# Fetching each expert tile's W1 and biases by DMA into a ring of four, in place of keeping all experts on chip and copying with ScalarE

## The edit

`near_sb` and the loads that filled it in the first part (W1, b1, b2 of each expert: 24 DMA issues) are gone. The host lays W1, b1 and b2 of an expert side by side, a row of 644 floats (2,576 bytes) for each partition. SyncE now waits for `expert_ready`, reads the expert of a tile into a register and fetches that expert's block of 330 KB into one of four `near` buffers. The first four fetches are issued ahead of the wait for the scatters; then come eight pages, then page and block in turn. A block beyond the fourth waits until TensorE, ScalarE and VectorE are done with the block four tiles back. ScalarE's copy is removed, and of the four ReLUs of a tile ScalarE now does three and VectorE one; the semaphore for ScalarE's part comes after the third W1 matmul.

```diff
@@ -87,7 +87,7 @@
 
 
 def decoder_kernel(nc, x_tok, x_t, x_scale, ctx_t, mask, attn_kt, attn_v, wq, wq_swap, wk, wk_swap, wv, wo, bo,
-                   router_w, router_b, w1, b1, w2, b2, consts, out):
+                   router_w, router_b, near_w, w2, consts, out):
     with ExitStack() as ctx:
         def sb(name, shape, dt=F32):
             return ctx.enter_context(nc.sbuf_tensor(name, shape, dt))
@@ -188,8 +188,7 @@
         expert_of = sb("expert_of", [P, FT], I32)
 
 
-        near_sb = sb("near_sb", [P, E * NEAR])
-        near = [sb(f"near{n}", [P, NEAR]) for n in range(2)]
+        near = [sb(f"near{n}", [P, NEAR]) for n in range(RING)]
         w2_sb = sb("w2_sb", [P, E * FB * D])
         xs = [sb(f"xs{n}", [P, ROW]) for n in range(FT)]
         xst = [sb(f"xst{n}", [P, P]) for n in range(2)]
@@ -226,8 +225,8 @@
         ps_vl = psum("ps_vl", [P, BANK])
         ps_v = ps_vl[:, 0:D]
         ps_log = ps_vl[:, D:D + E]
-        ps_ha = [ps_s[:, 0:F // 2], ps_pt[:, 0:F // 2]]
-        ps_hb = [ps_bt[:, 0:F // 2], ps_bt[:, BANK:BANK + F // 2]]
+        ps_ha = [ps_s[:, 0:F - P], ps_pt[:, 0:F - P]]
+        ps_hb = [ps_bt[:, 0:P], ps_bt[:, BANK:BANK + P]]
         ps_xs = [ps_p[:, 0:P], ps_vl[:, 0:P]]
         ps_y = [ps_sc[:, 0:D], ps_sc[:, BANK:BANK + D]]
@@ -259,7 +258,7 @@
         htb_copied = sem("htb_copied")
         y_ready = sem("y_ready")
         xb_ready = sem("xb_ready")
-        near_copied = sem("near_copied")
+        near_in = [sem(f"near_in{n}") for n in range(RING)]
         r3_ready = sem("r3_ready")
         st3_ready = sem("st3_ready")
         var3_ready = sem("var3_ready")
@@ -351,10 +350,6 @@
 
             def load_expert(e):
 
-                cols = e * NEAR
-                load(near_sb[:, cols:cols + F], w1[:, bass.ts(e, F)], weights_in)
-                load(near_sb[:, cols + F:cols + F + FB], b1[:, bass.ts(e, FB)], weights_in)
-                load(near_sb[:, cols + F + FB:cols + NEAR], b2[:, bass.ts(e, D)].to_broadcast([P, D]), weights_in)
                 load(w2_sb[:, bass.ts(e, FB * D)], w2[:, bass.ts(e, FB * D)], weights_in)
 
             def slot(a, p, q, r, w, c):
@@ -388,13 +383,32 @@
             load(cst[:, C_COS:], consts[:, C_COS:], consts_in)
             pipeline(slot)
 
+            def load_page(j):
+                sp.dma_start(xs[j][:, :], pages[j * P:(j + 1) * P, :]).then_inc(xs_in[j], 16)
+
+            def load_near(j):
+                if j >= RING:
+                    sp.wait_ge(h_ready, 2 * (j - RING) + 2)
+                    sp.wait_ge(hta_copied, j - RING + 1)
+                    sp.wait_ge(htb_copied, j - RING + 1)
+                    sp.wait_ge(xb_ready, j - RING + 1)
+                expert = sp.value_load(expert_of[0:1, j:j + 1], min_val=0, max_val=E - 1)
+                sp.dma_start(near[j % RING][:, :], near_w[bass.ds(expert * P, P), :]).then_inc(near_in[j % RING], 16)
+
+            sp.wait_ge(expert_ready, 1)
+            for j in range(RING):
+                load_near(j)
             sp.wait_ge(scattered, NT * 16)
-            for j in range(FT):
-                sp.dma_start(xs[j][:, :], pages[j * P:(j + 1) * P, :]).then_inc(xs_in[j], 16)
+            for j in range(2 * RING):
+                load_page(j)
+            for j in range(RING, FT):
+                if j + RING < FT:
+                    load_page(j + RING)
+                load_near(j)
 
         CONSTS = 3 * 16
         PROJ = 9 * 16
-        WEIGHTS = E * 4 * 16
+        WEIGHTS = E * 16
         SETUP = 5
 
         @block.tensor
@@ -593,16 +607,15 @@
                     nc.tensor.transpose(ps_xs[x.place % 2], xs[x.index][:, 0:D], ident).then_inc(xst_ready, 1)
                 if h:
 
-                    pe.wait_ge(near_copied, h.done)
+                    pe.wait_ge(near_in[h.place], h.landed)
                     pe.wait_ge(xst_copied, h.done)
                     wait_before(pe, hta_copied, h, 2)
                     wait_before(pe, htb_copied, h, 2)
                     for f in range(FB):
-                        into = (ps_ha if f < FB // 2 else ps_hb)[h.place % 2]
-                        mm = nc.tensor.matmul(into[:, (f % 2) * P:(f % 2 + 1) * P],
-                                              near[h.place % 2][:, f * P:(f + 1) * P], xst[h.place % 2][:, :],
+                        into = ps_ha[h.place % 2][:, f * P:(f + 1) * P] if f < FB - 1 else ps_hb[h.place % 2]
+                        mm = nc.tensor.matmul(into, near[h.place][:, f * P:(f + 1) * P], xst[h.place % 2][:, :],
                                               start=True, stop=True)
-                        if f % 2 == 1:
+                        if f >= FB - 2:
                             mm.then_inc(h_ready, 1)
                 if y:
                     expert = pe_expert.pop(y.index)
@@ -721,24 +734,15 @@
                     if x.index >= 2:
                         act.wait_ge(h_ready, 2 * (x.index - 1))
                     nc.scalar.copy(xst[x.place % 2][:, :], ps_xs[x.place % 2]).then_inc(xst_copied, 1)
-                if x:
-
-                    expert = act_expert.pop(x.index)
-                    wait_before(act, hta_copied, x, 2)
-                    wait_before(act, htb_copied, x, 2)
-                    wait_before(act, xb_ready, x, 2)
-                    nc.scalar.copy(near[x.place % 2][:, :], near_sb[:, bass.ts(expert, NEAR)]
-                                   ).then_inc(near_copied, 1)
                 if h:
                     act.wait_ge(h_ready, h.index * 2 + 1)
                     wait_before(act, y_ready, h, 2)
-                    for f in range(FB // 2):
+                    act.wait_ge(near_in[h.place], h.landed)
+                    for f in range(FB - 1):
                         cols = slice(f * P, (f + 1) * P)
                         relu = nc.scalar.activation(ht_sb[h.place % 2][:, cols], ps_ha[h.place % 2][:, cols], ACT.Relu,
-                                                    bias=near[h.place % 2][:, F + f:F + f + 1])
+                                                    bias=near[h.place][:, F + f:F + f + 1])
                     relu.then_inc(hta_copied, 1)
-                if x and x.done < FT:
-                    act_expert[x.done] = act.value_load(expert_of[0:1, x.done:x.done + 1], min_val=0, max_val=E - 1)
                 if done:
                     act.wait_ge(var3_ready, done.done)
                     wait_before(act, rstd3_ready, done, 2)
@@ -751,9 +755,6 @@
             pipeline(slot)
             exp_logits(NB - 1)
             nc.scalar.activation(std3[0][:, :], eps[:, :], ACT.Sqrt)
-            act.wait_ge(expert_ready, 1)
-            act.wait_ge(weights_in, WEIGHTS)
-            act_expert = {0: act.value_load(expert_of[0:1, 0:1], min_val=0, max_val=E - 1)}
             expert_pipeline(act, expert_slot)
 
         @block.vector
@@ -1002,17 +1003,15 @@
             def expert_slot(x, h, y, done):
                 if h:
 
-                    dve.wait_ge(near_copied, h.done)
+                    dve.wait_ge(near_in[h.place], h.landed)
                     dve.wait_ge(h_ready, h.index * 2 + 2)
                     wait_before(dve, y_ready, h, 2)
-                    for f in range(FB // 2, FB):
-                        relu = nc.vector.tensor_scalar(ht_sb[h.place % 2][:, f * P:(f + 1) * P],
-                                                       ps_hb[h.place % 2][:, (f % 2) * P:(f % 2 + 1) * P],
-                                                       near[h.place % 2][:, F + f:F + f + 1], 0.0, ALU.add, ALU.max)
+                    relu = nc.vector.tensor_scalar(ht_sb[h.place % 2][:, (FB - 1) * P:], ps_hb[h.place % 2],
+                                                   near[h.place][:, F + FB - 1:F + FB], 0.0, ALU.add, ALU.max)
                     relu.then_inc(htb_copied, 1)
                     dve.wait_ge(xs_in[h.index], 16)
                     wait_before(dve, r3_ready, h, 2)
-                    nc.vector.scalar_tensor_tensor(out=xb[h.place % 2][:, :], in0=near[h.place % 2][:, F + FB:],
+                    nc.vector.scalar_tensor_tensor(out=xb[h.place % 2][:, :], in0=near[h.place][:, F + FB:],
                                                    scalar=xs[h.index][:, D + 1:ROW],
                                                    in1=xs[h.index][:, 0:D],
                                                    op0=ALU.mult, op1=ALU.add).then_inc(xb_ready, 1)
@@ -1048,8 +1047,6 @@
             nc.vector.memset(idle_sb[:, :], 0.0).then_inc(idle_set, 1)
             pipeline(slot)
             last_batch()
-            dve.wait_ge(weights_in, WEIGHTS)
-            dve.wait_ge(expert_ready, 1)
             expert_pipeline(dve, expert_slot)
 
         @block.gpsimd
@@ -1208,10 +1205,10 @@
         "wv": i["L0_xattn_Wv"].reshape(D, HPAIR, 2, HD).transpose(0, 2, 1, 3).reshape(D, D),
         "wo": i["L0_xattn_Wo"].reshape(OCT, CG, PD, D).transpose(1, 0, 2, 3).reshape(D, D), "bo": i["L0_xattn_bo"].reshape(1, D),
```

(8 more changed lines are left out.)

## What the kernel has to compute

```python
logits = jnp.einsum('bsd,de->bse', x.astype(jnp.float32), router_W) + router_b
probs = jax.nn.softmax(logits, axis=-1)
top1 = jnp.argmax(probs, axis=-1)
mask = jax.nn.one_hot(top1, N_EXPERTS, dtype=x.dtype)
gates = mask * probs.astype(x.dtype)
h = jax.nn.relu(jnp.einsum('bsd,edf->besf', x, W1) + b1[:, None, :])   # W1: 8 x 128 x 512
y = jnp.einsum('besf,efd->besd', h, W2) + b2[:, None, :]               # W2: 8 x 512 x 128
out = jnp.einsum('bse,besd->bsd', gates, y)
...
x = _layernorm(x + ffn(x))
```

## The kernel as it stood

| | before |
|---|---|
| median of three runs | 237.88 us |
| the profiled execution, its own time | 236.82 us |
| its span in the trace | 235.0 us |
| TensorE, VectorE, ScalarE, GpSimd busy | 86%, 74%, 51%, 38% |
| the ScalarE copy into `near` (L730) | 23 times, mean 0.73 us |
| 16 DMA engines, 190 to 200 us of the span | share 0.10, 28 GB/s |
| granted TensorE clock, 180 to 190 us, then 190 to 220 us | 0.83, then 1.00 |
| DMA of W1 into `near_sb`, 256 KB each, issue to landing | 3.2 us |

### One profiled run, no edit

One profiled execution on the slowest core, in us unless ns is written; L12 is line 12 of the kernel. 1 busy time (PEld: TensorE's weight loads), 2 busy tenths in 40 slices (PEclk: granted clock), 3 DMA queues, 4 the chain that ended last, 5 costly groups with the idle time before them and its releaser, 6 DMA issues. The chain is left out here.

```text
span 235.0 us, 6711 instructions
## 1 busy us (share of the span) xinstructions
PE 202.2 (86%) x2209; PEld 149.4 (64%) x2209; DVE 173.7 (74%) x558; ACT 120.3 (51%) x360; POOL 89.7 (38%) x161
## 2 busy tenths in 40 slices
PE   6898899999999999999995999892297999999940
PEld 1364478568667568668664686471144999999930
DVE  0176697897888697888968998886631699999960
ACT  2224455455465355465382553560404688888720
POOL 1024432343252243252243563656450044455551
PEclk9999999999999999999997999996569899999995
DMA  4832777774399211211211010000114521111000
GB/s 140 257 105 68 194 217 216 216 202 127 82 202 151 70 40 61 87 46 41 85 53 39 20 42 0 27 25 23 35 34 101 119 57 33 34 36 32 31 17 0
DMA packets 25809, 19.79 MB, mean 84 GB/s; under 512 B 6679, under 2 KB 20764, under 8 KB 25776
## 3 DMA queue, kind: packets, MB, share of 16 engines
q1 hardware_dynamic: 24528, 17.25, 28.8%
q0 software_dynamic: 1248, 2.12, 2.8%
HBM read 15.70 MB, written 4.10 MB: 84 GB/s over the span
## 5 line engine op out<-in xcount | busy, mean ns | idle before, releaser
L1127 POOL DMA_INDIRECT out<-res,xs x23 | 22.4, 972 | 32.4 <-DVE res L1044 30.9
L1059 POOL TENSOR_SCALAR ve<-mv 128x1 f32<-128x1 f32 x32 | 6.2, 194 | 67.0 <-DVE mv L821 38.6
L803 DVE TENSOR_REDUCE sc_max<-ps_sc 128x16 f32<-128x1024 f32 x16 | 19.6, 1223 | 13.6 <-PE ps_sc L413 13.6
L667 ACT ACTIVATE p_sb<-s_sb,s_nmax 128x512 f32<-128x512 f32 x16 | 11.5, 721 | 31.7 <-DVE s_nmax L780 31.7
L709 ACT ACTIVATE kbd<-qkt,cst 128x128 f32<-128x128 f32 x64 | 20.4, 389 | 9.3 <-POOL qkt L1107 9.2
L613 PE MATMUL ps_sc<-w_sb,ht_sb 128*128 x184 | 25.0, 280 | 0.2 <-issue 0.2
L413 PE MATMUL ps_sc<-kbd,qkt 32*64 32x256 f32 x256 | 21.1, 398 | 4.1 <-ACT kbd L709 2.1
L613 PEld LDWEIGHTS ps_sc<-w_sb,ht_sb 128*128 128x128 f32 x184 | 23.1, 197 | 0.4 <-issue 0.4
L696 ACT ACTIVATE pbt<-ps_bt 128x512 f32<-128x512 f32 x32 | 17.4, 595 | 8.4 <-PE ps_bt L451 8.4
L1009 DVE TENSOR_SCALAR ht_sb<-ps_bt,near 128x128 f32<-128x128 f32 x46 | 13.9, 344 | 9.7 <-PE ps_bt L602 8.6
L466 PE MATMUL ps_s<-kt_sb,xt 128*128 128x512 f32 x32 | 18.6, 665 | 1.7 <-DMA scale_bc<-in_x_scale 1.7
(11 more groups left out here) (169 smaller groups left out, 483.1 us busy)
## 6 DMA issues: line engine op xcount, KB each, us to landing
scale_bc<-in_x_scale SPq DMA_DIRECT2D x32, 128.0 KB, 3.1
near_sb<-in_w SPq DMA_DIRECT2D x8, 256.0 KB, 3.2
w_sb<-in_w SPq DMA_DIRECT2D x8, 256.0 KB, 4.1
pages<-blank SPq DMA_DIRECT2D x1, 1495.0 KB, 12.0
xs<-pages SPq DMA_DIRECT2D x23, 65.0 KB, 2.1
xt<-in_x_t SPq DMA_DIRECT2D x16, 64.0 KB, 2.2
xk<-in_x_tok SPq DMA_DIRECT2D x16, 64.0 KB, 2.6
ct<-in_ctx_t SPq DMA_DIRECT2D x16, 64.0 KB, 1.9
```

The costliest lines, as they stand in the source:

```text
L803: nc.vector.tensor_reduce(sc_max[:, :], ps_sc[:, :].rearrange("p (h k) -> p h k", k=S), AX.X, ALU.max).then_inc(scmax_ready, 1)
L1127: pool.indirect_dma_start(out, bass.IndirectOffsetOnAxis(xs[done.index][:, D:D + 1].bitcast(U32), 0), res[done.place][:, :], None, bounds_ ...
```

## Forecast, written ahead of the run

The prediction took TensorE's matmuls, 1.90 us a slot, to set the pace. It summed 237.88 + 0.8 (fetch traffic at the start) - 0.1 (first copy gone) = about 238.6 us, range 237.2 to 241.2.

## On the chip

The edit cost 2.0% of the run time.

| | before | changed |
|---|---|---|
| median, us (first comparison) | 237.76 (236.7 to 238.15) | 242.04 (240.87 to 242.58) |
| ratio, with its 95% interval | | 1.0195 (1.0133 to 1.0257) |
| the same two kernels in a later comparison | 237.12 | 240.78, ratio 1.0173 (1.0121 to 1.0225) |
| span of the profiled execution | 235.0 | 240.5 |

The kernel became slower by 3.7 to 4.3 us. Forecast were 238.6 us and at most 241.2. Behind a median stand the lowest and the highest execution, behind a ratio its 95% interval.

The account below looks back on a forecast made before the run.

Parts of the forecast that it names:

- The steady slot: Steady slots of the expert stage: TensorE's matmuls run 1.90 us without a gap, so the change removes nothing from the path.
- ScalarE's copy and the spared ReLU: Steady slots: ScalarE falls from about 1.9 to 1.5 us, VectorE loses 0.3 us; neither was waited for, no gain.
- the removed early loads: First part of the kernel: these loads gave TensorE hardly any waits, so nothing was counted for removing them.
- the first copy: Start of the expert stage: the copy into the first near buffer ends at 180.05; removing it gains about 0.1 us.
- The start: Before the first page: four block fetches delay last scatter and first page by 0.5 to 1 us; 0.8 us counted.
- its own window: Start of the expert stage: four blocks at 1.3 us each, 5.2 us in all, move from about 174 to 179 us.
- The clock: After the first page's wait: a longer pause may keep TensorE's clock low a little longer, within the 0.8 us counted.
- The ring: Near buffers in steady slots: about 5.7 us from release to use against a 3.2 us landing plus SyncE's work; holds narrowly.
- the time passes 241 us: Steady slots, the case against the ring: if its fetches fall behind, each slot grows and the time passes 241 us.

## Looking back

### Why the prediction had the direction and missed the size

**Main cause.** The change made the kernel slower mainly because its first four weight blocks, 1.3 MB, are fetched after the routing step, in the few microseconds in which the last scatter and the first page have to pass through the same 16 DMA engines. With these four moved to the first part of the kernel, and the 19 later ones kept, the kernel took 236.54 us, 0.9978 of the time before (0.9924 to 1.0032), where the change as it was has 1.0195 (1.0133 to 1.0257). With these four where the change has them and no later ones it took 238.64 us, 1.0095 (1.0055 to 1.0136). From the last routing step to TensorE's first transpose the traces have 8.6 to 9.1 us in each of the six executions with the four fetches there, and 5.9 to 6.1 us in the three without.

**The steady slot is TensorE's: right.** The forecast took 1.90 us of matmuls as the pace and gave no credit for ScalarE's copy and the spared ReLU. The slots stayed at 1.89 us, ScalarE and VectorE only idled more, and with all the fetches out of the stage the kernel took 235.21 us, 0.997 (0.9924 to 1.0016): no measurable gain. That also bears out the nothing it counted for the removed early loads; the 0.1 us that it credited for the first copy is too small for these runs to show.

**The start was mis-sized: the step that failed.** The forecast had the four blocks move from about 174 to 179 us, so that the last scatter and the first page would land 0.5 to 1 us later, and it counted 0.8 us with the clock. In the profiled execution the last scatter took 3.79 us for 2.46 and the page 3.23 for 1.80: 2.76 us. The rate was taken well (238 to 322 GB/s from 176 to 182 us, against 255 assumed). What it had wrong is first the price of the overlap: its own window covers the whole of the scatter (174.40 to 176.86) and of the page (176.88 to 178.68) of the kernel before, and yet it gave both together less than either lost, 1.33 and 1.43 us. And the traffic came later than it said. SyncE asked for the first block at 174.84, 1.08 us behind the routing step's end, and the fourth issue ended 3.77 us later, as each next block has a register read ahead of it. So the traffic lay at 176 to 182 us, where the forecast's window, moved by the 0.8 us by which this execution's routing step was later, would have ended at 180.

SyncE's own issues stand close behind as a second condition for the page load. In the profiled execution they ended at 178.61 and the scatter at 179.01. In the traced execution of the second comparison the scatters had landed, and it was the issues that held the page load back, until 177.88; that stretch took 8.61 us. But they are not what makes it long: with the four issued from ScalarE's queue, and so nothing in SyncE's way, the page still came 3.66 us after it was asked for, and the stretch took 8.87 us.

The Trainium skill's page "DMA: Bandwidth & Descriptors", section "Issuing engines are not separate DMA queues", says that DMAs which ScalarE, SyncE or GpSimd start run on the same 16 engines and interleave. This case agrees: from the routing step to the first transpose it was 8.87 us with the fetches on ScalarE's queue, 8.81 us on SyncE's.

**The clock: named, but small in the sum.** The forecast let a longer pause keep the clock low a little longer. TensorE idled 3.7 us for the page, and the granted clock was 0.50 until about 188 us. With ten matmuls on idle data ahead of the stage in place of six, which fill the pause, the clock stayed at 1.00, and five pages' transposes lay 5.94 us apart from first to last, where the changed kernel had 8.17 and 6.95 us. The traced execution of the kernel before has 7.70 us there, with the clock at 0.50 from 181 to 184 us, so it too paid for a pause, and against it the changed kernel lost only 0.47 us in the slower of the two executions and none in the other. The traces of the two kernels without the first fetches there have 6.13 and 6.04 us, at a clock of 1.00. Whether that is a gain of the change or the luck of single executions is open: the kernel before varies too, and of its 25 executions in one comparison the six with the highest mean granted clock (0.953 to 0.954) took 234.65 to 235.23 us, the others (0.933 to 0.948) 235.53 us or more. In time the warmed kernel took 239.84 us beside 240.78, which is less than the traces say and not clear of noise.

The page "TensorE: Matmul & The Clock Gate" of the Trainium skill says in "What's actually happening" that the throttled clock is the default and activity releases it. That agrees with 0.50 behind the idle time and 1.00 where the warm-up filled it.

**The ring: it did not always hold.** The forecast expected the four buffers to be refilled in time, narrowly, with transfers of 1.8 us in a slot of 1.90. The share of the DMA engines in the changed kernel's steady slots was 0.76 to 0.90. In one execution a block took 6.12 us to land and TensorE idled 1.12 us; from the fifth page to the end it took 49.94 us against 48.48 before, 1.46 us more. Another execution of the same kernel had no wait (48.49 us). Of the five traces with all later fetches in full four have late blocks, with waits of TensorE's weight loads of 0.6 to 1.4 us in all; of the three with half the bytes or none no one has. With half the bytes in each later fetch that stretch was 48.53 us, but the median was only 0.3 us lower, 240.5 beside 240.78 us. The forecast had said that the time passes 241 us if these fetches fall behind and each slot grows. The first comparison passed it, 242.04 us, but the slots did not grow, and the larger part of the loss lies at the start.

**The sum.** In the first profiled execution 2.76 us for the late page, 0.47 us from the first to the fifth transpose and 1.46 us in the steady slots make 4.69 us; the remaining 0.8 us of the span's 5.5 lie ahead of the routing step, whose start moved from execution to execution with no relation to the edits. By the ratios of four kernels (with and without the first fetches at the start of the stage, with and without the later ones) the first cost 1.25% without the later and 2.17% with them, so about 3 to 5 us, and the later ones 0.08% without the first and 1.00% with them, up to 2.4 us. How much the later ones cost, and whether the two add up or make each other worse, stays open: each ratio is known to about half a per cent.

### What to carry to other kernels

Where a stage begins with a small transfer on the critical path, look at what else is asked for just then: a prefetch that is issued "ahead of the wait" can still lie on the transfers that end the wait, and here it cost them 2.76 us, and as much from another queue. Place a prefetch by when its bytes move, which is its issue plus the register read and the spacing of the issues, and not by the line it stands on; if it can't be done much earlier, letting the small critical transfer go first is worth a try, though no run here did. And where nobody waits for an engine, taking a copy off it gains nothing: here it gained nothing that could be measured, and the DMA traffic that took its place cost time.

### What the runs showed of the hardware

Four fetches at a register's address took SyncE 3.73 to 3.79 us to issue back to back, and ScalarE 3.60 us: in two traces 1.11 to 1.22 us passed from one start of SyncE's to the next, though the issue itself shows about 0.35 us and the longest part of the register read 0.27 to 0.35 us. At a DMA share of 0.76 to 0.89 one 330 KB block, the slowest in the chain of waits, took 6.12 us from issue to landing. And the start of the routing step, some 170 us in, moved by 2.2 us (171.45 to 173.60) between six executions that did the same work before it, more than some of the effects studied, so stages were compared from an event inside the kernel.
